# Moving VectorE's statistics later in its order, thinning TensorE's waits for z, and cutting one prologue load finer, in a wavelet pre-activation kernel

## What was changed

Five edits. The statistics of units 2 to 7 of the next image go to later places in VectorE's order: a table by unit and range replaces the list by unit (unit 2, for example, from unit 1's ranges 0 to 4 to unit 1's ranges 2 to 4 and unit 2's range 3; unit 7 from unit 5's ranges 0 to 2 to unit 5's ranges 3 and 4), `sum_moments` goes from behind unit 5's range 2 to behind its range 4, and the sum and the pick of the shift go one unit down. TensorE waits for z once a unit, at range 2 (3 in unit 0), for all of the unit's ranges, or not at all in the last image, where a wait of `channels` for `ps_c`'s bank implies it. The prologue's last unit is loaded in four parts (cut behind tiles 5, 10, 18), not three. VectorE waits for the coefficients behind the Newton step, not ahead of the reciprocal. TensorE's idle products go from 20 to 18.

```
-PART = {v: (2, 4) if v >= STRIPS - 2 else (2,) for v in range(STRIPS)}
+PART = {v: (1, 2, 4) if v == STRIPS - 1 else (2, 4) if v == STRIPS - 2 else (2,) for v in range(STRIPS)}
-SHIFT_AT = 3
+SHIFT_AT = 4
-STATS = [(0, 1), (2, 3), (4,), (5,), (6,), (7,), (), ()]
+STATS = {(n, j): () for n in range(UNITS) for j in range(RANGES)} | {
+    (0, j): ((0, j), (1, j)) for j in range(RANGES)} | {
+    (1, 2): ((2, 0),), (1, 3): ((2, 1),), (1, 4): ((2, 2),),
+    (2, 0): ((3, 0),), (2, 1): ((3, 1),), (2, 2): ((3, 2),), (2, 3): ((2, 3), (2, 4)), (2, 4): ((3, 3), (3, 4)),
+    (3, 0): ((4, 0),), (3, 1): ((4, 1),), (3, 2): ((4, 2),), (3, 3): ((4, 3), (4, 4)), (3, 4): ((5, 0),),
+    (4, 0): ((5, 1),), (4, 1): ((5, 2),), (4, 2): ((5, 3), (5, 4)), (4, 3): ((6, 0),), (4, 4): ((6, 1), (6, 2)),
+    (5, 0): ((6, 3),), (5, 1): ((6, 4),), (5, 3): ((7, 0), (7, 1)), (5, 4): ((7, 2), (7, 3), (7, 4))}
...
+            def z_waited(b, n, j):
+
+                if n + 1 == STRIPS:
+                    return False
+                return (b + 1 == B and n + 2 < STRIPS) or j != (3 if n == 0 else 2)
...
-                else:
-                    pe.wait_ge(z_ready, z_count(b, n + 1, j))
+                elif not z_waited(b, n, j):
+                    pe.wait_ge(z_ready, z_count(b, n + 1, j if n + 1 == STRIPS else RANGES - 1))
...
-            idle(20)
+            idle(18)
...
-                if b == 0:
-
-                    dve.wait_ge(coef_ready, 3)
                 dve.wait_ge(std_ready, b + 1)
                 link(nc.vector.reciprocal(inv0[:, :], std_sb[:, :]))
...
                 link(nc.vector.tensor_scalar(newton[:, :], newton[:, :], -0.5, 1.5, ALU.mult, ALU.add))
+                if b == 0:
+
+                    dve.wait_ge(coef_ready, 3)
...
-                            for u in STATS[n]:
-
-                                for piece in (range(2 * j, min(2 * j + 2, RANGES)) if u + 1 == UNITS else (j,)):
-                                    unit_stats((b + 1) * UNITS + u, piece)
-                        if following and n + 1 == SUMS_UNIT and j == 2:
+                            for u, piece in STATS[n, j]:
+                                unit_stats((b + 1) * UNITS + u, piece)
+                        if following and n + 1 == SUMS_UNIT and j + 1 == RANGES:
                             sum_moments(b + 1)
...
                         for j in range(RANGES):
-                            for u in STATS[0]:
-                                unit_stats(UNITS + u, j)
+                            for u, piece in STATS[0, j]:
+                                unit_stats(UNITS + u, piece)
```

More of the change, by code:

```diff
@@ L61 @@
 SHIFT_UNITS = UNITS // 2
-SHIFT_AT = 3
+SHIFT_AT = 4
 SUMS_UNIT = UNITS - 2
 SUMS_RANGE = 3
-STATS = [(0, 1), (2, 3), (4,), (5,), (6,), (7,), (), ()]
+STATS = {(n, j): () for n in range(UNITS) for j in range(RANGES)} | {
+    (0, j): ((0, j), (1, j)) for j in range(RANGES)} | {
[5 rows of a table added]
+assert sorted(p for at in STATS.values() for p in at) == [(u, j) for u in range(UNITS) for j in range(RANGES)]
 RS = 4
```

## What the kernel has to compute

```
def reference(x, h):
    g = x.reshape(B, H, W, 32, 8)
    m = mean(g, axis=(1, 2, 4)); s = var(g, axis=(1, 2, 4))
    out = ((g - m) / sqrt(s + 1e-5)).reshape(x.shape)
    for axis in (1, 2, 3):
        lo, hi = split(out, 2, axis)
        out = recon(lo, hi, h0, h1, axis)      # zero-stuff, filter with h0 and h1, add
    return x + out
```

## The kernel as it stood

| what | value |
|---|---|
| time of the profiled execution | 415.74 us |
| span of its slowest core (core 4) | 414.2 us |
| spans of the 8 cores | 405.6 to 414.2 us |
| mean granted TensorE clock, median of each die | 1.000 and 0.996 |
| PE busy | 356.5 us (86%) |
| DVE busy | 242.8 us (59%) |
| ACT busy | 178.7 us (43%) |
| DMA share, 45 to 300 us | 0.97 to 1.02 by window |
| DMA rate, 45 to 300 us | 287 to 345 GB/s by window |
| DMA share, 340 to 400 us | 0.47 to 0.61 |
| chain that ended last | PE 57%, DMA 23%, SPq 7%, DVE 6% |

### Profiler output for the unedited kernel

One profiled execution on the slowest core, in us unless ns is written; L12 is line 12 of the kernel. 1 busy time (PEld: TensorE's weight loads), 2 busy tenths in 40 slices (PEclk: granted clock), 3 DMA queues, 4 the chain that ended last, 5 costly groups with the idle time before them and its releaser, 6 DMA issues.

```text
span 414.2 us, 14497 instructions; the slowest of 8 cores (405.6 to 414.2 us)
## 1 busy us (share of the span) xinstructions
PE 356.5 (86%) x6116; PEld 343.9 (83%) x6116; DVE 242.8 (59%) x535; ACT 178.7 (43%) x356; POOL 37.5 (9%) x62
## 2 busy tenths in 40 slices
PE   0000999999999989999998999979998989999995
PEld 0000988999999989999998999869997989999995
DVE  2689746898655519783658439575558513333343
ACT  0010034444447474344447464424446475455470
POOL 0000322000000130000000130000000130000000
PEclk9999999999999999999999999999999999999998
DMA  7999999999999999999999999999997657555626
GB/s 201 321 338 335 319 330 322 323 306 301 319 324 282 313 319 329 307 300 338 281 337 310 347 288 326 319 312 359 300 329 289 191 196 280 218 205 207 207 104 203
DMA packets 17920, 119.43 MB, mean 288 GB/s; under 512 B 2496, under 2 KB 3008, under 8 KB 6976
## 3 DMA queue, kind: packets, MB, share of 16 engines
q1 hardware_dynamic: 13392, 86.01, 68.0%
q0 software_dynamic: 4464, 32.51, 19.3%
HBM read 84.95 MB, written 33.55 MB: 286 GB/s over the span
## 4 chain that ended last, share of the span: by engine, by line
PE 57%; DMA 23%; SPq 7%; DVE 6%; issue 4%; POOL 1%; ACT 1%; DVEq 0%; ACTq 0%; POOLq 0%
PE ps_hw L428 37%; PE ps_c L402 19%; DMA x_ring<-x 16%; DMA masks_sb<-masks 4%; SPq L286 3%; DMA out<-resid 3%; DVE records L536 3%; SPq L288 2%; DVE resid L667 2%; ACT z L496 1%; SPq L293 0%; DVE sums L573 0%; PE ps_stat L370 0%; SPq L294 0%; POOL taps_sb L334 0%
## 5 line engine op out<-in xcount | busy, mean ns | idle before, releaser
L428 PE MATMUL ps_hw<-m_hw,z 128*64 128x112 f32 (+1 forms) x3212 | 231.0, 265 | 7.3 <-DVE resid L667 4.5
L496 ACT ACTIVATE z<-ps_c 64x448 f32<-64x448 f32 (+1 forms) x310 | 157.1, 507 | 166.4 <-PE ps_c L402 162.8
L428 PEld LDWEIGHTS ps_hw<-m_hw,z 128*64 128x64 f32 (+1 forms) x3212 | 214.4, 152 | 13.7 <-DVE resid L667 6.0
L667 DVE TENSOR_TENSOR resid<-ps_hw,resid 128x496 f32<-128x496 f32 (+2 forms) x160 | 98.7, 617 | 99.0 <-PE ps_hw L428 90.4
L536 DVE BATCH_NORM_STATS2 records<-x_ring 128x6 f32<-128x512 f32 (+1 forms) x192 | 114.3, 636 | 51.0 <-DMA x_ring<-x 50.8
L402 PE MATMUL ps_c<-mc_full,x_ring 115*64 115x96 f32 x2816 | 135.8, 247 | 4.1 <-issue 2.6
L402 PEld LDWEIGHTS ps_c<-mc_full,x_ring 115*64 115x64 f32 x2816 | 123.4, 137 | 9.2 <-ACT z L496 4.6
L362 POOL DMA_DIRECT2D out<-resid x31 | 16.7, 537 | 278.6 <-DVE resid L671 278.6
L370 PE MATMUL ps_stat<-shares,ones 128*128 128x18 f32 (+1 forms) x16 | 3.2, 282 | 30.1 <-DVE shares L578 30.1
L370 PEld LDWEIGHTS ps_stat<-shares,ones 128*128 128x128 f32 x16 | 2.6, 204 | 30.7 <-issue 30.2
L353 POOL COPY stash<-z 64x768 f32<-64x768 f32 (+1 forms) x20 | 17.3, 864 | 42.0 <-ACT z L496 42.0
(11 more groups left out here) (27 smaller groups left out, 24.3 us busy)
## 6 DMA issues: line engine op xcount, KB each, us to landing
resid<-resid_in SPq DMA_DIRECT2D x32, 1024.0 KB, 17.4
out<-resid POOLq DMA_DIRECT2D x31, 1024.0 KB, 12.5
x_ring<-x SPq DMA_DIRECT2D x18, 1408.0 KB, 18.5
x_ring<-x SPq DMA_DIRECT2D x6, 896.0 KB, 17.9
x_ring<-x SPq DMA_DIRECT2D x8, 640.0 KB, 19.8
x_extra<-extra SPq DMA_DIRECT2D x4, 1200.0 KB, 25.0
x_ring<-x SPq DMA_DIRECT2D x6, 768.0 KB, 18.8
x_ring<-x SPq DMA_DIRECT2D x8, 512.0 KB, 22.4
```

The lines of the kernel that those rows point to most:

```text
L428: mm = nc.tensor.matmul(ps_hw[g % BANKS_HW][at:at + step, i * OWN:i * OWN + N1], z[:, FIRST[j] + i, at:at + step], m_hw[:, (n + 1) % 2, :] ...
L496: ins = nc.scalar.activation(to[:, :, q, :], src[q * 64:q * 64 + 64, 0:n * CO].rearrange("p (n c) -> p n c", c=CO), ACT.Copy)
L667: ins = nc.vector.tensor_tensor(r, src[:, 0:size], r, ALU.add)
```

## Expected

Until about 330 us TensorE and the loads were taken to bind the kernel, coupled by VectorE. 416.4 - 3 (three image changes) - 0.6 (prologue) = 412.8 us, range 408 to 417.

## Timing with the edit

New time over old: 0.9943, so faster.

| | before | after |
|---|---|---|
| device time, median of 22 runs each | 415.03 us (412.53 to 417.91) | 412.73 us (410.11 to 414.73) |
| ratio, 95% interval | | 0.9943 (0.9923 to 0.9963) |
| profiled execution: time, span of its slowest core | 415.74, 414.2 us | 414.73, 413.1 us |
| spans of the 8 cores in it, mean | 405.6 to 414.2, 410.9 us | 404.1 to 413.1, 407.9 us |

The kernel is 0.57% faster, 2.3 us. The profiled page after shows its slowest core, core 2; before it was core 4.

A forecast was written before the change was run, and what follows sets the result against it.

The forecast's parts named there:

- TensorE waits 6.9 us for adds, and 3 to 6 of them can be had: Until about 330 us: TensorE stands 4.5 + 2.4 = 6.9 us for VectorE's late adds; 3 to 6 us counted as its own.
- Not all reaches the end: the DMA engines are full, so x lands no earlier: Last unit of x may land no earlier than 310 us; TensorE can reach the shares up to 2.2 us earlier.
- The statistics moved later put the wait where TensorE has ranges in hand: Later statistics take away most of VectorE's waits (40.9 us for x) or put them where TensorE has ranges in hand.
- 3 us net for the three images: At the three image changes: 3 us taken as the net gain, since not all of the 3 to 6 us reaches the end.
- 0.6 us from the prologue: Prologue: finer cut removes at most the 0.49 us wait before the last unit's records, later coefficients a few tenths; 0.6 us taken.
- Fewer waits for z: zero: TensorE's fewer waits for z put at zero: products already follow without gaps, next unit's z is done before range 2.
- The way to be slower, moments too late for TensorE's turn: Moments behind unit 5's last range: if x lands late, TensorE stands 1 to 2 us per image, about 420 us; slower chance 0.09.

## Review

### Why the forecast of 412.8 us held, and which of its steps did not

The change made the kernel 0.57% faster (interval 0.37 to 0.77%), 415.03 to 412.73 us; forecast were 3.6 us, 0.9%, which is more than that interval allows. That 412.8 us was met to 0.1 us is luck: the forecast started from 416.4 us, the median of three runs, where 22 runs give 415.03, and a start 1.3 us too high cancelled a gain 1.3 us too large.

**Main cause.** VectorE takes the next image's statistics between its adds, and a statistic whose x has not landed holds up the adds behind it, until TensorE has no output bank left. The new order puts the statistics, above all those of the last unit of the image, where x has mostly landed (VectorE's wait for x fell from 32.1 to 3.3 us a core), and the moments behind the adds. With this order alone the kernel took 0.9945 of the time before (0.9907 to 0.9983); with all of the change but the order, 0.998 (0.995 to 1.0009). With the whole change but the last unit's statistics and the moments in their old place, 0.9994 (0.9963 to 1.0025). The spans of the cores, averaged over the eight cores and over the same runs, say the same: 413.0 us for the kernel before on that chip, 411.6 with the order alone (1.4 less, plus or minus 0.9 at 95%), 412.5 with all but the order (0.5 less, plus or minus 0.6), and 413.4 with the last unit and the moments in their old place (0.4 more, plus or minus 0.9). So that place carries the gain, as far as these figures part them; in that last run four statistics also stood in one range, which may be a part of what it lost. With half of the resid loads left out, the whole change with the old and with the new order ran at 0.9931 and 0.9928 of the full kernel before: where loads are not late the order shows no gain.

How the old place costs is seen in the kernel before, core 4, timeline around the end of image 3's statistics:

```profile
310.02 1.61 DVE L536 BATCH_NORM_STATS2 records<-x_ring 128x6 f32<-128x512 f32 x3 [4.84 <-DMA x_ring<-x]
311.55 0.66 DVE L667 TENSOR_TENSOR resid<-ps_hw,resid 128x496 f32<-128x496 f32 x1
...
314.62 0.56 DVE L604 TENSOR_SCALAR dev<-records,shift 128x80 f32<-128x80 f32 x3
...
316.81 0.20 DVE L578 TENSOR_TENSOR shares<-sums,gmask_sb 128x36 f32<-128x36 f32 x1
316.99 1.27 DVE L667 TENSOR_TENSOR resid<-ps_hw,resid 128x432 f32<-128x432 f32 x2
317.65 1.37 PE L428 MATMUL ps_hw<-m_hw,z 128*64 128x112 f32 x24 [1.88 <-DVE resid L667]
```

VectorE waits 4.84 us for x, has three ranges still to add, and goes through the moments (314.62 to 317.01) before it adds two of them; TensorE stands 1.88 us.

**Step by step.**

- *TensorE waits 6.9 us for adds, and 3 to 6 of them can be had.* On that core, yes; but it was the worst of eight. The mean was 3.5 us, and 0.7 after. The 2.8 us recovered in the mean lie just under the forecast band, which came from the slowest core alone.
- *Not all reaches the end: the DMA engines are full, so x lands no earlier.* Right. VectorE began on the last x before the fourth image at 307.6 us before and at 307.7 after (means over the cores that waited). The forecast had TensorE take up the last shares 2.2 us after they stood ready; it was 2.0 us, as they were finished at 317.01 and taken up at 319.02, and 316.81 is when VectorE began them. With the wait for x taken away altogether (statistics read from a tile that nothing loads), the kernel with the old order came only to 0.995 (0.9923 to 0.9976), no further than the change, nor than the new order alone on the same chip (0.9945). The lateness moves to the other load of the same queue: VectorE's wait for resid was 1.2 us a core before, 12.0 after the change, and 29.8 in that run.
- *The statistics moved later put the wait where TensorE has ranges in hand.* Half right, and what it left out took a part back. Of the 2.8 us a core, 1.9 us returned at two places that the forecast did not price inside its 3 us: TensorE waits for the shares of the later moments (0.7 us a core) and for the matrix copy (1.2 us), which stands behind unit 7's first add, and that add behind its resid. In the changed kernel, core 2:

```profile
235.13 0.68 DVE L680 TENSOR_TENSOR resid<-ps_hw,resid 128x496 f32<-128x496 f32 x1 [2.87 <-DMA resid<-resid_in]
235.73 0.25 DVE L656 COPY mc_full<-ps_stat 128x96 f32<-128x96 f32 x1
...
236.12 1.11 PE L409 MATMUL ps_c<-mc_full,x_ring 115*64 115x96 f32 x19 [2.08 <-DVE mc_full L656]
```

- *3 us net for the three images.* Probably oversized. The order alone took 417.02 us against 418.88; by the ratio it gave 0.55%, 2.3 us, and its interval of 0.2 to 0.9% still holds 3 us. The whole change, though, gave only 2.3 us (1.5 to 3.2).
- *0.6 us from the prologue.* Nothing of it is seen: the first matrix copy begins at 52.73 us before and 52.72 us after, mean of eight cores. The 0.49 us wait for the last unit's x had 0.38 us of it come back, one part later: with the finer cut VectorE can begin sooner, but it still stands at the last part. In single executions the start scatters over 1 to 2 us between cores, so a few tenths could hide; but with all of the change except the order it began at 53.4 us, no earlier either.
- *Fewer waits for z: zero.* Nothing speaks against it: all edits but the order together are at 0.998, an interval that includes no change, and up to 0.5% cannot be ruled out.
- *The way to be slower, moments too late for TensorE's turn,* did happen. With the whole change TensorE waited 0.7 us a core for the shares, 1.41 us at most at one time, and less in all than it no longer waited for adds. With the order alone it waited 2.3 us a core for the shares and 1.3 for the matrix, in one execution, which is more than the 2.5 us saved on adds, and the kernel was still faster in the timed runs.

**What stays open.** In the two profiled executions the mean span fell by 3.0 us. TensorE's waits with a name fell by only 0.7 us of these, and its nameless waits by 2.0 (3.4 to 1.4). With the order alone, in its one profiled execution, the named waits even summed to more than before (5.3 against 3.9 us a core). So that the order carries the gain rests on the timed runs; the split of the gain over kinds of wait does not, as it rests on single executions, whose mean span scatters by about 1 us. Why nameless waits are fewer after the change was not found, and that they are a part of the gain is not ruled out.

### What to carry to other kernels

Where one engine serves another between reads of freshly loaded data, place each read by when its load lands and not by when the reader has time, and above all keep a long dependent block (here 2.4 to 2.7 us of moments) from coming while the other engine's buffers are owed. When the loads run at their full rate, removing one wait can move it to the next load on the queue, as it did here; ask what stands behind that one (here the matrix copy behind the first add) before counting the gain. And take the price of a wait over all cores: the page of the slowest core showed twice the mean.

### What the runs showed of the hardware

**TensorE stops inside a row of products that waits for nothing.** With the whole change and half of the resid loads left out, no load is late any more; core 5 of that kernel shows this ("issue" is idle time for which the profile names nothing):

```profile
286.22 1.57 PE L410 MATMUL ps_c<-mc_full,x_ring 115*64 115x96 f32 x33
...
290.39 3.09 PE L410 MATMUL ps_c<-mc_full,x_ring 115*64 115x96 f32 x35 [2.61 <-issue]
```

The 33rd product is in the midst of a range, where no instruction waits on a semaphore. Such stops last up to 3.3 us and recur at the same places: one of 0.45 to 1.34 us near 148 us on all eight cores of the kernel before. They came to 3.4 us a core before the change, 1.4 after, and 6.2 in the kernel before with half of the resid loads left out. A queue of the DMA engines that the profile's page calls instruction moves 0.79 MB in 48 packets in each of these kernels:

```profile
q8 instruction: 48, 0.79, 0.8%
```

That is 16 KB a packet. The Trainium skill, Runtime: NRT & Kernel Launch, section Instruction fetch mechanics, says that an engine's stream is refilled by DMA in blocks of 16 KiB while it executes, and that this is mostly hidden. The size of the packets agrees. That a late block is what stopped TensorE is argued from this and was not shown by a run.

**A stop can cost again through the clock.** In the changed kernel, core 2, TensorE waited 2.58 us for an add, for whose resid VectorE had waited 8.47 us. These are the timeline there, with a like row of 68 products later in the same kernel, and the windows around it (PE, PEld, DVE, ACT and POOL busy, granted clock, DMA share, GB/s):

```profile
192.35 0.68 DVE L680 TENSOR_TENSOR resid<-ps_hw,resid 128x496 f32<-128x496 f32 x1 [8.47 <-DMA resid<-resid_in]
...
193.08 1.60 PE L441 MATMUL ps_hw<-m_hw,z 128*64 128x112 f32 x24 [2.58 <-DVE resid L680]
...
194.46 4.45 PE L409 MATMUL ps_c<-mc_full,x_ring 115*64 115x96 f32 x68
...
310.78 3.18 PE L409 MATMUL ps_c<-mc_full,x_ring 115*64 115x96 f32 x68
```

```profile
175.00:190.00 15.00, 15.00 (x232) 14.36 (x233) 7.63 (x18) 5.07 (x10) 0.53 (x1) 1.00 0.98 318
190.00:205.00 15.00, 12.43 (x175) 12.01 (x171) 10.14 (x20) 5.06 (x10) 0.53 (x1) 0.89 0.99 303
205.00:220.00 15.00, 15.00 (x274) 14.56 (x270) 8.82 (x18) 7.15 (x14) 0.53 (x1) 1.00 1.00 344
```

The granted clock is 0.89 in the 15 us that hold the stop and 1.00 on both sides: a part of them ran at the lower level, 1.2 GHz, and (1 - 0.89) x 15 = 1.7 us were lost beside the 2.6 us of the wait. In windows of 1 us the clock is 1.00 up to 194 us, then 0.54, 0.50, 0.50 and 0.75, and 1.00 again from 198: it fell after TensorE had taken up work again, and the 68 products that ran meanwhile took 4.45 us and not 3.18. Over the eight cores the clock took 1.3 us before and 1.4 after, so it is no part of the gain.
